# Four of 32 adds per head moved from GpSimd to accumulating DMAs

### What does this kernel compute?

```python
sim = jnp.einsum('pbnhd,pkhd->pbnhk', q, pk_keys)        # two halves, 64 scores each
scores, idx = jax.lax.top_k(sim, PK_TOPK)
...
index = (idx0[..., :, None] + idx1[..., None, :])        # idx1 is times NUM_KEYS
score = (scores[0][..., :, None] + scores[1][..., None, :])
final_scores, pk_idx = jax.lax.top_k(score, FINAL_TOPK)
final_scores = jax.nn.softmax(final_scores, axis=-1)
k = jnp.einsum('bnhk,bnhkd->bnhd', kv_scores, keys_table[ind])
v = jnp.einsum('bnhk,bnhkd->bnhd', kv_scores, values_table[ind])
```

### What does the change do?

Steps 16, 17, 30 and 31 of each head get their sums in two slots of their own (`sum_sb`). ScalarE copies the first scores into both slots (after steps 5 and 6, and 19 and 20), and GpSimd's queue issues one accumulating DMA for two steps (ahead of steps 9 and 23) that adds the second scores out of DRAM. A second array in DRAM, `s1x`, holds these rows side by side; SyncE stores them with eight small DMAs beside each large store of second scores. The other 28 steps keep their spread and their add. The diff, cut to its core:

```diff
+SUM_AT, FILL_AT, ISSUE_AT = (16, 30), (5, 19), (9, 23)
+SUMS = len(SUM_AT)
+BY_DMA = tuple(x + k for x in SUM_AT for k in range(2))
+ADDS = 2 * CH - len(BY_DMA)
...
+        s1x = nc.dram_tensor("s1x", (H, SUMS, 2, 2 * WIDE), F32, kind="Internal").ap()
+        sum_sb = sb("sum_sb", [128, 2, WIDE])
...
+        def sums(h, c):
+            return sum_sb[:, (c - BY_DMA[0]) % 2] if c in BY_DMA else d_sb[:, (nth(h, c) - 1) % ND]
...
                 sp.dma_start(s1d[p, :, 0:WIDE], s1f[:, p]).then_inc(s.s1_stored, 16)
+                if p:
+                    sp.wait_ge(s.s1x_stored, 64 * SUMS * p)
+                for q in range(2):
+                    for i in range(SUMS):
+                        for j in range(2):
+                            at = q * NK + 2 * SUM_AT[i] + j
+                            sp.dma_start(s1x[2 * p + q, i, j].rearrange("(k n) -> k n", k=2), s1f[at:at + 3:2, p]).then_inc(s.s1x_stored, 16)
...
                 for c in range(2 * CH):
-                    spread(h, c)
+                    if c not in BY_DMA:
+                        spread(h, c)
...
-                tt(d_sb[:, c % ND], sp_sb[:, c % NS], s0r[:, h % 2], ALU.add).then_inc(s.dp_ready, 1)
+                tt(sums(h, c), sp_sb[:, n % NS], s0r[:, h % 2], ALU.add).then_inc(s.dp_ready, 1)
+
+            def add_by_dma(h, i):
+                if i == 0:
+                    pool.wait_ge(s.s1x_stored, 64 * SUMS * (h // 2 + 1))
+                pool.wait_ge(s.filled, h * SUMS + i + 1)
+                nc.gpsimd.dma_start(sum_sb[:].rearrange("p a n -> p (a n)"),
+                                    s1x[h, i].unsqueeze(0).broadcast_to([NK, 2, 2 * WIDE]), accum_op=ALU.add).then_inc(s.sum_in, 16)
             for h in range(H):
                 for c in range(2 * CH):
-                    add(h, c)
+                    if c in ISSUE_AT:
+                        add_by_dma(h, ISSUE_AT.index(c))
+                    if c not in BY_DMA:
+                        add(h, c)
...
             def exps(h, c):
-                act.wait_ge(s.dp_ready, NS + nth(h, c))
+                if c in BY_DMA:
+                    act.wait_ge(s.sum_in, 16 * (h * SUMS + BY_DMA.index(c) // 2 + 1))
+                else:
+                    act.wait_ge(s.dp_ready, NS + nth(h, c))
...
+            def fill(h, i, k):
+                if k == 0:
+                    act.wait_ge(s.s0_out, 2 * h + 2)
+                    n = h * SUMS + i
+                    if n:
+                        act.wait_ge(s.w_ready, 2 * ND + 2 * ((n - 1) // SUMS * 2 * CH + SUM_AT[(n - 1) % SUMS] + 1) + 2)
+                last = nc.scalar.copy(sum_sb[:, k], s0r[:, h % 2])
+                if k:
+                    last.then_inc(s.filled, 1)
...
                     exps(h, c)
+                    for i in range(SUMS):
+                        if c - FILL_AT[i] in (0, 1):
+                            fill(h, i, c - FILL_AT[i])
```

More of the change, by code:

```diff
@@ L118 @@
 pk_m pk_mc xz_ready unit_done unit_out first_done next_done cut_es z_done z_out z_stored z_in s0_done s0_out
-s1_stored settled even_ready
+s1_stored settled even_ready sum_in filled s1x_stored
 sp0 sp1 sp2 sp3 sp4 sp5 sp6 sp7 dp_ready e_ready w_ready w_used acc0_done acc_read
@@ L282, in nth, with earlier @@
         def nth(h, c):
-            return h * 2 * CH + c + 1
+            return h * ADDS + c + 1 - sum(x <= c for x in BY_DMA)
+        def sums(h, c):
+            return sum_sb[:, (c - BY_DMA[0]) % 2] if c in BY_DMA else d_sb[:, (nth(h, c) - 1) % ND]
+        def earlier(n):
+            return n // ADDS * 2 * CH + [c for c in range(2 * CH) if c not in BY_DMA][n % ADDS]
         firw = part(s0t[:], [128, NEARS, 2, D], stage=1)
@@ L337, in store_second @@
                 sp.dma_start(s1d[p, :, 0:WIDE], s1f[:, p]).then_inc(s.s1_stored, 16)
+                if p:
[5 more added lines that the diff above has]
+                            sp.dma_start(s1x[2 * p + q, i, j].rearrange("(k n) -> k n", k=2), s1f[at:at + 3:2, p]).then_inc(s.s1x_stored, 16)
             def spread(h, c):
-                sp.wait_ge(s.dp_ready, nth(h, c))
+                n = nth(h, c) - 1
+                sp.wait_ge(s.dp_ready, n + 1)
                 if c == 0 and h % 2 == 0:
@@ L345, in spread @@
                 src = s1d.rearrange("a p n -> (a p) n")[at:at + 2]
-                sp.dma_start(sp_sb[:, c % NS], src[:, 0:WIDE].unsqueeze(0).broadcast_to([NK, 2, WIDE])
-                             ).then_inc(sp_in[c % NS], 16)
+                sp.dma_start(sp_sb[:, n % NS], src[:, 0:WIDE].unsqueeze(0).broadcast_to([NK, 2, WIDE])
+                             ).then_inc(sp_in[n % NS], 16)
             def store_z(h):
@@ L371, in expert_weights @@
                     sp.wait_ge(s.s1_stored, 16 * (H // 2))
+                    sp.wait_ge(s.s1x_stored, 64 * SUMS * (H // 2))
                 sp.dma_start(moew[:, i], moe_w[:, i]).then_inc(s.in_moe_w, 16)
@@ L508, in add @@
             def add(h, c):
-                pool.wait_ge(sp_in[c % NS], 16 * (h * (2 * CH // NS) + c // NS + 1))
-                pool.wait_ge(s.w_ready, 2 * (h * 2 * CH + c) + 2)
+                n = nth(h, c) - 1
+                pool.wait_ge(sp_in[n % NS], 16 * (n // NS + 1))
+                if n >= ND:
+                    pool.wait_ge(s.w_ready, 2 * ND + 2 * earlier(n - ND) + 2)
                 if c == 0:
                     pool.wait_ge(s.s0_out, 2 * h + 2)
-                tt(d_sb[:, c % ND], sp_sb[:, c % NS], s0r[:, h % 2], ALU.add).then_inc(s.dp_ready, 1)
+                tt(sums(h, c), sp_sb[:, n % NS], s0r[:, h % 2], ALU.add).then_inc(s.dp_ready, 1)
[5 more added lines that the diff above has]
+                                    s1x[h, i].unsqueeze(0).broadcast_to([NK, 2, 2 * WIDE]), accum_op=ALU.add).then_inc(s.sum_in, 16)
             for h in range(H):
                 for c in range(2 * CH):
-                    add(h, c)
+                    if c in ISSUE_AT:
+                        add_by_dma(h, ISSUE_AT.index(c))
+                    if c not in BY_DMA:
+                        add(h, c)
             pool.wait_ge(s.s1_stored, 16 * (H // 2))
@@ L628, in first_out @@
                 if half == 0 and h > 1:
-                    act.wait_ge(s.dp_ready, NS + (h - 1) * 2 * CH)
+                    act.wait_ge(s.dp_ready, NS + (h - 1) * ADDS)
                 lo, hi = SPLIT[half]
@@ L711, in exps @@
             def exps(h, c):
-                act.wait_ge(s.dp_ready, NS + nth(h, c))
+                if c in BY_DMA:
+                    act.wait_ge(s.sum_in, 16 * (h * SUMS + BY_DMA.index(c) // 2 + 1))
+                else:
+                    act.wait_ge(s.dp_ready, NS + nth(h, c))
                 for a, (lo, hi) in enumerate(SPLIT):
                     act.wait_ge(s.w_ready, 2 * (h * 2 * CH + c) + a + 2 * ND - 1)
-                    nc.scalar.activation(ps[:, a, 0:hi - lo], d_sb[:, c % ND, lo:hi], ACT.Exp,
+                    nc.scalar.activation(ps[:, a, 0:hi - lo], sums(h, c)[:, lo:hi], ACT.Exp,
                                          bias=eps_sb[:, 2:3]).then_inc(s.e_ready, 1)
+            def fill(h, i, k):
[7 more added lines that the diff above has]
+                    last.then_inc(s.filled, 1)
             def residual_in():
@@ L1059, in weigh @@
                     dve.wait_ge(s.e_ready, 2 * (h * 2 * CH + c) + a + 1)
-                    nc.vector.scalar_tensor_tensor(w_sb[:, c % NW, lo:hi], d_sb[:, c % ND, lo:hi], 0.0, ps[:, a, 0:hi - lo],
+                    nc.vector.scalar_tensor_tensor(w_sb[:, c % NW, lo:hi], sums(h, c)[:, lo:hi], 0.0, ps[:, a, 0:hi - lo],
                                                    ALU.is_ge, ALU.mult).then_inc(s.w_ready, 1)
```

### What does the profiler show before the change?

One profiled execution on the slowest core, in us unless ns is written; L12 is line 12 of the kernel. 1 busy time (PEld: TensorE's weight loads), 2 busy tenths in 40 slices (PEclk: granted clock), 3 DMA queues, 4 the chain that ended last, 5 costly groups with the idle time before them and its releaser, 6 DMA issues.

```text
span 544.2 us, 8529 instructions
## 1 busy us (share of the span) xinstructions
PE 524.2 (96%) x2122; PEld 307.7 (57%) x2122; DVE 429.1 (79%) x1552; ACT 380.2 (70%) x876; POOL 448.0 (82%) x352
## 2 busy tenths in 40 slices
PE   4799899999999999999999999999999999999997
PEld 3457465655565556555655565555555555566553
DVE  3359789889989998999799988988987777764323
ACT  3425687878786869687878777787778878752271
POOL 6830799999999999999999999999999999910000
PEclk9999999999999999999999999999999999999998
DMA  8004889989888999998889888888988997300000
GB/s 247 2 2 141 280 281 288 311 295 329 283 289 273 306 277 299 304 344 301 276 286 315 281 290 283 314 281 269 279 306 287 279 284 252 95 1 1 0 1 15
DMA packets 50017, 125.79 MB, mean 231 GB/s; under 512 B 5760, under 2 KB 6480, under 8 KB 49968
## 3 DMA queue, kind: packets, MB, share of 16 engines
q1 hardware_dynamic: 49680, 124.96, 70.8%
q10 hardware_dynamic: 288, 0.30, 0.2%
HBM read 123.43 MB, written 1.80 MB: 230 GB/s over the span
## 4 chain that ended last, share of the span: by engine, by line
PE 72%; DVE 13%; ACT 5%; issue 5%; POOL 3%; DMA 1%; SPq 0%; DVEq 0%; POOLq 0%; ACTq 0%
PE ps L1463 49%; DVE rings L1060 6%; PE ps L1581 3%; POOL rings L513 2%; ACT ps L715 2%; PE ps L1370 1%; PE ps L1500 1%; PE ps L1497 1%; PE ps L1509 1%; PE ps L1618 1%; PE ps L1610 1%; PE ps L1479 1%; PE ps L1407 1%; PE ps L1655 1%; PE ps L1530 1%
## 5 line engine op out<-in xcount | busy, mean ns | idle before, releaser
L513 POOL TENSOR_TENSOR rings<-sp_sb,s0t 128x770 f32<-128x770 f32 x256 | 420.4, 1676 | 16.0 <-ACT s0t L631 16.0
L1463 PE MATMUL ps<-rings,tab_sb 128*128 128x384 f32 (+1 forms) x1024 | 359.4, 496 | 2.8 <-issue 1.2
L715 ACT ACTIVATE ps<-rings,eps_sb 128x384 f32<-128x384 f32 (+1 forms) x512 | 278.6, 576 | 85.9 <-DVE rings L1060 70.4
L1060 DVE SCALAR_TENSOR_TENSOR rings<-rings,ps 128x384 f32<-128x384 f32 (+1 forms) x512 | 260.4, 550 | 50.9 <-ACT ps L715 43.2
L1463 PEld LDWEIGHTS ps<-rings,tab_sb 128*128 128x128 f32 x1024 | 182.7, 189 | 137.0 <-DVE rings L1060 38.4
L952 DVE MATCH_REPLACE8 zbc<-zbc,kv 128x64 f32<-128x64 f32 x96 | 19.1, 207 | 0.0
L1301 PE MATMUL ps<-const_sb 128*128 128x384 f32 x44 | 19.1, 570 | 0.0
L782 ACT ACTIVATE sp_sb<-ps,bn 128x386 f32<-128x386 f32 x16 | 10.5, 671 | 9.9 <-PE ps L1610 5.2
L956 DVE MAX8 zbc<-zbc 128x8 f32<-128x64 f32 x98 | 16.1, 212 | 0.0
L1581 PE MATMUL ps<-s0t 128*128 128x386 f32 x44 | 16.1, 501 | 0.0
L948 DVE MAX8 zbc<-kv 128x8 f32<-128x64 f32 x96 | 15.8, 211 | 0.3 <-ACT kv L601 0.3
(11 more groups left out here) (307 smaller groups left out, 537.8 us busy)
## 6 DMA issues: line engine op xcount, KB each, us to landing
sp_sb<-s1d SPq DMA_DIRECT2D x256, 385.0 KB, 4.6
tab_sb<-in_table SPq DMA_DIRECT2D x64, 256.0 KB, 4.9
zbc<-zd SPq DMA_DIRECT2D x8, 384.5 KB, 6.1
s1d<-s0t SPq DMA_DIRECT2D x4, 385.0 KB, 5.0
s0t<-in_moe_w SPq DMA_DIRECT2D x5, 256.0 KB, 5.5
zbc<-in_pkw SPq DMA_DIRECT2D x1, 256.0 KB, 4.4
wqo_sb<-in_wqo SPq DMA_DIRECT2D x1, 256.0 KB, 4.6
const_sb<-in_const ACTq DMA_DIRECT2D x1, 224.5 KB, 3.7
```

What stands on the lines that cost most here:

```text
L513: tt(d_sb[:, c % ND], sp_sb[:, c % NS], s0r[:, h % 2], ALU.add).then_inc(s.dp_ready, 1)
L715: nc.scalar.activation(ps[:, a, 0:hi - lo], d_sb[:, c % ND, lo:hi], ACT.Exp, bias=eps_sb[:, 2:3]).then_inc(s.e_ready, 1)
L1060: nc.vector.scalar_tensor_tensor(w_sb[:, c % NW, lo:hi], d_sb[:, c % ND, lo:hi], 0.0, ps[:, a, 0:hi - lo], ALU.is_ge, ALU.mult).then_inc(s ...
L1463: last = mm(ps[:, 4 + a, 0:hi - lo], tab_sb[:, c // GRP, c % GRP], w_sb[:, c % NW, lo:hi], start=(c == 0), stop=(c == 2 * CH - 1))
```

### What were the times without the change?

| what | before |
|---|---|
| time, median of 3 runs | 546.18 us (545.74 to 548.17) |
| the profiled execution's own time | 545.97 us |
| span of its trace | 544.2 us |
| TensorE busy (matmul) | 524.2 us, 96% |
| GpSimd busy | 448.0 us, 82% |
| VectorE busy | 429.1 us, 79% |
| ScalarE busy | 380.2 us, 70% |
| DMA, mean over the span | 231 GB/s |

### What happened to the run time?

The edit cost 1.8% of the run time.

| what | before | with the change |
|---|---|---|
| time, median of 6 runs each | 546.05 us | 555.87 us (554.99 to 556.30) |
| ratio of times, 95% interval | | 1.0178 (1.0163 to 1.0192) |
| the profiled execution's own time | 545.97 us | 556.02 us |
| span of its trace | 544.2 us | 554.2 us |
| GpSimd busy | 448.0 us | 412.2 us |

The account below looks back on a forecast made before the run. GpSimd's gapless adds set 52.5 us per head, the ScalarE-VectorE loop behind nearly as slow: 51.3 us, plus 1.7 us of copies, gives 53.0 us. That is 0.5 us more per head, 4 us over eight: 550 us, range 539 to 560.

Parts of the forecast that it names:

- the direction: Whole kernel: slower than before, by 4 us; chances were slower 0.47, faster 0.28, within half a per cent 0.25.
- The sum behind the forecast: Per head: 51.3 us with instant adds plus 1.7 us for copies, 53.0 against 52.5 us.
- the room: Eight-head loop: what instant GpSimd adds could save, 1.2 us per head, 10 us in all.
- the copies: ScalarE, four per head: 0.8 us each; one falls into a wait, three delay the loop 0.57 us each, 1.7 us per head.
- GpSimd's DMA issues: Two per head on GpSimd, priced by no row: should stay hidden in 5 us of slack.
- the DMAs: Accumulations: same useful bytes plus reading the target; expected in time, as slots are wanted about 15 us after issue.

### Why was the prediction wrong?

**The main cause of the 9.8 us is ScalarE's copies of the first scores after steps 19 and 20.** With the four copies per head put alone into the kernel before, it took 554.04 us against 545.65 us; in the trace its eight heads were 7.1 us longer. With the change complete but its copies cut from 770 columns to 2, it took 546.36 us, a ratio of 1.0025 (0.9993 to 1.0056). With the change, the pair after steps 19 and 20 lengthens steps 18 to 23 in one head from 8.01 to 9.06 us, and over the eight heads by 6.9 us of the 9.9 us that they are longer in the trace.

Right: the direction. The forecast was 550 us, 4 us more than before; 9.8 us were lost, and the time lay inside the range of 539 to 560 us. The sum behind the forecast did not hold.

**The step that failed: the room.** The forecast read ScalarE's waits for GpSimd, 7.4 us over six heads, as time that fewer adds would give back: 1.2 us per head, 10 us in all, to be set against the copies. They gave back next to nothing. With copies of 2 columns ScalarE's waits for GpSimd fell from 7.4 to 0.2 us, and GpSimd itself idled 26.4 us in the same stretch; yet these six heads, the second to the seventh, took 315.0 us against 315.4 us before. The waits lay in front of a longer one. In one head ScalarE waited 0.69 us for GpSimd ahead of step 22 and then 1.10 us for VectorE ahead of step 23. Without the first wait the second was 1.55 us, because VectorE masks scores there and comes to its next multiply only 1.7 us later. GpSimd, busy without a gap, needed 52.5 us for the adds of a head, and with GpSimd relieved the loop behind it needed 52.5 us as well. The same idle time can take in a copy for free, but it gives no time back.

Right in kind, wrong in size: the copies. A copy took 0.82 us, as estimated from shorter ones (0.8 us; the longer of the two rows, 0.48 us, is one of 386 columns and not of 384, which changes nothing). The forecast let one of the four fall into a wait and charged 0.57 us for each of three, 1.7 us per head. Two fell into a wait: after steps 5 and 6 VectorE masks scores, and in one head step 5 to step 7 took 4.03 us in the trace with the copies and 4.03 us in that with 2 columns. Only in the first head, which has no scores to mask, did this pair cost 0.4 us. The other two cost 0.9 us per head on the mean. With that second pair moved under the other mask, after steps 21 and 22, the kernel took 548.84 us.

The Trainium skill's page "VectorE: DVE Perf Modes", in its section on the TRN2 errata, gives ScalarE 224 cycles plus one per column at 1.2 GHz between two places in SBUF: an estimate of 828 ns for 770 columns and 188 ns for 2. The traces agree: 818 and 177 ns.

Put at nothing: GpSimd's DMA issues. The forecast expected them to stay hidden in the time that four fewer adds leave, and did not name the stop for the signal that the slots are filled. GpSimd waited 20.2 us over six heads ahead of its issues (11.8 us put down to the copies, 8.4 us to VectorE), and ScalarE then waited 4.7 us for sums in the steps behind. Steps 12 to 15 became 1.8 us longer over the eight heads. With the issues two steps later both waits were gone, these steps were as short as before, and the kernel took 554.07 us. In the first head, where ScalarE waited for GpSimd in most of the early steps already, the first issue's own 1.1 us showed: steps 8 to 11 were 0.8 us longer. Together that is about 2.6 us; the intervals are too wide to show it by times.

Right: the DMAs. The accumulations landed in 9.4 us, in time for steps that come some nine steps after the issue. The spreads took 5.1 instead of 4.6 us, and no wait of GpSimd was put down to one. The kernel with 2-column copies has the same DMAs and lost nothing to speak of.

That the forecast was off by 6 us and not by more was luck, as its errors in part offset each other. It set 10 us of room against 13.6 us for the copies, and nothing for the issues. The traces show hardly any room, about 7.3 us for the copies and about 2.6 us for the issues. What sets the 52 us of a head once neither GpSimd nor the copies do was not isolated. With 2-column copies VectorE's releases end nearly all of ScalarE's waits (60.4 us over six heads), and VectorE in turn waits 23.9 us for ScalarE. That kernel's chain of work that ended last lies to 75% on TensorE, so TensorE isn't ruled out.

### What carries over to other kernels?

A wait that the profile puts down to an engine is not the gain from making that engine faster: look at the next wait of the same waiter. If a longer one follows whose end doesn't depend on the waiter, the first is only part of it. When work is moved to an engine that is seldom idle, choose its place by the waits in that engine's timeline: the same two copies cost 0.9 us per head on the mean after steps 19 and 20, and nothing after steps 21 and 22 in the seven heads in which VectorE masks scores there.

### What did the runs show of the hardware?

An add on GpSimd that follows a DMA issue looks longer in the trace than it is: with the change the mean span of an add rose from 1676 to 1910 ns, yet 224 of them kept GpSimd busy for 374.6 us, 1.67 us each, as their spans overlap (before: 420.4 us for 256, 1.64 us each). Read the pace of GpSimd here from busy time over count, not from the mean of one.

An accumulating DMA of 770 KB took GpSimd 0.97 us to issue and 9.4 us to land. The Trainium skill says on the page "Perfetto Trace Analysis", section "DMA Instruction — SWDGE (GPSIMD)", that the end of such an instruction in a profile is when its descriptors are written, not when the data has moved. The trace agrees, 0.97 against 9.4 us.
